# Head-channel tiles turned through DRAM and by 32x32 block transposes on VectorE, in a Mamba-2 layer on 8 cores

### Which function is being tuned?

```python
residual = x
h = x * rsqrt(mean(x * x, -1) + EPS) * norm_w
proj = einsum('bsd,od->bso', h, in_proj_w)       # gate 8192, hidden 8192, B 1024, C 1024, dt 128
hBC = silu(causal_conv(hBC, conv_w, conv_b))     # 4 taps along the tokens, per channel
hid = hBC[..., :D_INNER].reshape(b, s, 128, 64)  # heads x head channels
dt = softplus(dt + dt_bias)
A = -exp(A_log)
D_res = Dp[None, None, :, None] * hid
hid_dt = hid * dt[..., None]
...
Y_diag = einsum('bcijh,bcjhp->bcihp', M, hc)                          # within a chunk of 128 tokens
states = einsum('bclhn,bhcl,bclhp->bchpn', Bh, decay_states, hc)      # what each chunk leaves behind
...
y = (Y_diag + Y_off).reshape(b, S, H_M, P_M)[:, :s] + D_res
yg = y * silu(gate)                              # then a norm per group of 1024 channels
out = einsum('bsd,od->bso', y, out_proj_w)
x = layernorm(x + residual + out)
x = layernorm(x + ffn(x))                        # 512 -> 1376 -> 512, integer weights
```

### What does the change do?

For 62 of the 64 hidden tiles (all but the last two) the eight TensorE transposes are taken out. Silu now writes to a buffer of its own, `feat` (two slots; `conv` goes from three to two), and orders the tokens of those tiles by their quarter within a chunk. SyncE writes the tile, 512 KB, to a DRAM scratch, waits until it has landed, and loads it back with four DMAs of 128 KB, each into 32 partitions of `shuf`, in pieces of 1 KB, so that partition quarters and token quarters are swapped. VectorE then transposes 32x32 blocks of 128x1024 values from `shuf` into PSUM (`turned`, the same two banks), waits for it, and `hidden` reads them in runs of 32. B tiles and the last two hidden tiles are turned as before. SyncE's list is reordered; the size of a DMA scratch given to the compiler is changed too.

```diff
@@ -64,11 +64,14 @@
 N_HID = GROUPS * CH_TILES
 HALVES, PAIRS = N_HID // 4, N_HID // 2
 HALF_CH = 4 * P
+Q = 32
+QUARTERS = P // Q
 HALF_HEADS = HALF_CH // HEAD_DIM
 
 IDLE_START, IDLE_HALF, IDLE_NORM, IDLE_TURN = 18, 7, 18, 4
 SP_STEPS = 8
-RAW_SLOTS, SPLIT_SLOTS, CONV_SLOTS, HS_SLOTS, WO_RAW_SLOTS, WO_SLOTS = 4, 3, 3, 3, 2, 4
+RAW_SLOTS, SPLIT_SLOTS, CONV_SLOTS, HS_SLOTS, WO_RAW_SLOTS, WO_SLOTS = 4, 3, 2, 3, 2, 4
+FEAT_SLOTS, SHUF_SLOTS = 2, 2
 
 
 def is_b(k):
@@ -89,6 +92,21 @@
     return [hid_of(k - lag)] if 0 <= k - lag < N_TILES and not is_b(k - lag) else []
 
 
+def on_pe(m):
+
+    return m >= N_HID - 2
+
+
+def is_turned(k):
+
+    return is_b(k) or on_pe(hid_of(k))
+
+
+def turns(k):
+
+    return len([i for i in range(k + 1) if is_turned(i)])
+
+
 def pair_at(k, lag):
     return [m // 2 for m in hid_at(k, lag) if m % 2]
 
@@ -112,15 +130,15 @@
 
 def mid_jobs(k):
 
-    jobs = [("turn", k - 2 if k > 3 else 0)] * (k >= 3) + [("yt", h) for h in yt_at(k, 1)]
+    jobs = [("turn", i) for i in ([0] if k == 3 else [k - 2]) if k >= 3 and is_turned(i)]
+    jobs += [("yt", h) for h in yt_at(k, 1)]
     jobs += [("past", p) for p in pair_at(k, 5) if p % 4 != 1]
     return jobs + [("gate", h) for h in half_at(k, 4)]
 
 
 def end_jobs(k):
 
-    jobs = [("turn", 1)] * (k == 3)
-    jobs += [("diag", h) for h in half_at(k, 4)] + [("past", p) for p in pair_at(k, 4) if p % 4 == 1]
+    jobs = [("diag", h) for h in half_at(k, 4)] + [("past", p) for p in pair_at(k, 4) if p % 4 == 1]
     jobs += [("c", g) for g in b_at(k, 0)]
     for h in dec_at(k):
         jobs += [("dec", 2 * h), ("dec", 2 * h + 1)]
@@ -140,6 +158,7 @@
 
 def build(nc, x, valid, norm_w, in_w, params, dt_bias, a_log, d_heads, out_w, w_ffn, s_ffn, s_down, out):
     cs_parts = nc.dram_tensor("cs_parts", (PARTS, HEADS, P), BF16).ap()
+    hid_rows = nc.dram_tensor("hid_rows", (SHUF_SLOTS, P, TOKENS), F32).ap()
 
     with ExitStack() as ctx:
         def sb(name, shape, dt=F32, where=ctx):
@@ -190,6 +209,8 @@
         wo_hi = sb("wo_hi", [P, WO_SLOTS, D_MODEL], F32R)
         wo_lo = sb("wo_lo", [P, WO_SLOTS, D_MODEL], F32R)
         conv = sb("conv", [P, CONV_SLOTS, TOKENS])
+        feat = sb("feat", [P, FEAT_SLOTS, TOKENS])
+        shuf = sb("shuf", [P, SHUF_SLOTS, QUARTERS, TOKENS // QUARTERS])
         c_feat = sb("c_feat", [P, 2, P])
         sums = ExitStack()
         a_tok = sb("a_tok", [P, CHUNKS, HEADS], F32, sums)
@@ -243,7 +264,8 @@
         var_col, rstd_ln = cols[:, 48:49], cols[:, 49:50]
 
         proj = [ctx.enter_context(nc.psum_tensor(f"proj{i}", [P, TOKENS], F32)) for i in range(2)]
-        turn_bank = [ctx.enter_context(nc.psum_tensor(f"turn{i}", [P, 512], F32)) for i in range(2)]
+        turned = ctx.enter_context(nc.psum_tensor("turned", [P, TOKENS], F32))
+        turn_bank = [turned[:, 0:512], turned[:, 512:]]
         misc_bank = [ctx.enter_context(nc.psum_tensor(f"misc{i}", [P, 512], F32)) for i in range(2)]
         x_bank = turn_bank + misc_bank
         sums_bank = [misc_bank[1], misc_bank[0]]
@@ -306,6 +328,9 @@
         schi_ready = sem("schi_ready")
         sclo_ready = sem("sclo_ready")
         cb_ready = sem("cb_ready")
+        hid_written = sem("hid_written")
+        shuf_loaded = [sem(f"shuf_loaded{i}") for i in range(SHUF_SLOTS)]
+        swap_ready = sem("swap_ready")
         hs_ready = sem("hs_ready")
         hshi_ready = sem("hshi_ready")
         hslo_ready = sem("hslo_ready")
@@ -455,6 +480,18 @@
                     cs_parts[part].rearrange("(g h) t -> h g t", g=GROUPS)).then_inc(rows_loaded, 16)
             load_flat(0)
 
+            def swap_quarters(m):
+                k, slot = tile_of(m), m % SHUF_SLOTS
+                sp.wait_ge(silu_ready, k + 1)
+                if m >= SHUF_SLOTS:
+                    sp.wait_ge(shuf_loaded[slot], 64 * (m // SHUF_SLOTS))
+                sp.dma_start(hid_rows[slot], feat[:, k % FEAT_SLOTS, :]).then_inc(hid_written, 16)
+                sp.wait_ge(hid_written, 16 * (m + 1))
+                if m >= SHUF_SLOTS:
+                    sp.wait_ge(swap_ready, m - SHUF_SLOTS + 1)
+                rows = hid_rows[slot].rearrange("(a i) (b t) -> b i a t", a=QUARTERS, b=QUARTERS)
+                for b in range(QUARTERS):
+                    sp.dma_start(shuf[b * Q:b * Q + Q, slot, :, :], rows[b]).then_inc(shuf_loaded[slot], 16)
 
             for k in range(N_TILES):
                 if 8 <= k + 4 < N_TILES:
@@ -462,14 +499,18 @@
                 for g in b_at(k, 3):
                     if g:
                         load_flat(g)
-                for h in half_at(k, 5):
-                    for t in range(4 * h, 4 * h + 4):
-                        load_out_tile(t + WO_RAW_SLOTS)
                 for g in b_at(k, 0):
                     if g + 1 < GROUPS:
                         load_c(g + 1)
                 for h in half_at(k, 4):
                     load_gate(h + 1)
+                for lag in (5, 6):
+                    for h in half_at(k, lag):
+                        load_out_tile(4 * h + 2 * (lag - 5) + WO_RAW_SLOTS)
+                        load_out_tile(4 * h + 2 * (lag - 5) + WO_RAW_SLOTS + 1)
+                for m in hid_at(k, 1):
+                    if not on_pe(m):
+                        swap_quarters(m)
 
             for t in range(4 * H2, N_HID):
                 load_out_tile(t)
@@ -707,19 +748,27 @@
                 g, ct = conv_tile(k)
                 act.wait_ge(tile_done, k + 1)
                 if k >= CONV_SLOTS:
-                    act.wait_ge(turn_done, k - CONV_SLOTS + 1)
+                    act.wait_ge(silu_ready, k - CONV_SLOTS + 1)
                 nc.scalar.activation(conv[:, k % CONV_SLOTS, :], proj[k % 2][:, :], ACT.Identity,
                                      scale=tap_col(g, ct, TAPS - 1), bias=bias_col(g, ct)).then_inc(tap_ready, 1)
 
             def silu(k):
                 act.wait_ge(conv_ready, k + 1)
-                ct = conv[:, k % CONV_SLOTS, :]
-                nc.scalar.activation(ct, ct, ACT.Silu).then_inc(silu_ready, 1)
+                if k >= FEAT_SLOTS:
+                    if is_turned(k - FEAT_SLOTS):
+                        act.wait_ge(turn_done, turns(k - FEAT_SLOTS))
+                    else:
+                        act.wait_ge(hid_written, 16 * (hid_of(k - FEAT_SLOTS) + 1))
+                src, dst = conv[:, k % CONV_SLOTS, :], feat[:, k % FEAT_SLOTS, :]
+                if not is_turned(k):
+                    src = src.rearrange("p (c b i) -> p c b i", b=QUARTERS, i=Q)
+                    dst = dst.rearrange("p (b c i) -> p c b i", b=QUARTERS, i=Q)
+                nc.scalar.activation(dst, src, ACT.Silu).then_inc(silu_ready, 1)
 
             def c_first_tap(g):
                 act.wait_ge(c_done, g + 1)
                 if g >= 2:
-                    act.wait_ge(turn_done, (g - 2) * GROUP_TILES + 1)
+                    act.wait_ge(turn_done, turns((g - 2) * GROUP_TILES))
                 src = misc_bank[MISC_JOBS.index(("c", g)) % 2]
                 nc.scalar.activation(c_feat[:, g % 2, :], src[:, TAPS:C_COLS], ACT.Identity,
                                      scale=tap_col(g, 1, TAPS - 1), bias=bias_col(g, 1)).then_inc(c_tap, 1)
@@ -729,7 +778,7 @@
                 nc.scalar.activation(c_feat[:, g % 2, :], c_feat[:, g % 2, :], ACT.Silu).then_inc(c_ready, 1)
 
             def scores_high(g):
-                act.wait_ge(turn_done, g * GROUP_TILES + 1)
+                act.wait_ge(turn_done, turns(g * GROUP_TILES))
                 if g >= 2:
                     act.wait_ge(past_done, 4 * (g - 1))
                 nc.scalar.activation(flat(sc_hi[:, g % 2, 0:4, :]), turn_bank[0][:, :], ACT.Copy)
@@ -1012,24 +1061,39 @@
 
             def hidden(m):
                 h, slot = m // 4, m % HS_SLOTS
-                dve.wait_ge(turn_done, tile_of(m) + 1)
+                own = slice(m % 4 * P, m % 4 * P + P)
                 if m >= HS_SLOTS:
                     dve.wait_ge(hslo_ready, m - HS_SLOTS + 1)
                 if h >= 2:
                     dve.wait_ge(diag_done, h - 1)
                     dve.wait_ge(yt_done, h - 1)
                     dve.wait_ge(sq_ready, h - 1)
-                for c0, c1 in ((0, 4), (4, PRE)):
-                    n = c1 - c0
-                    wt = weight[:, c0:c1, 2 * m:2 * m + 2].unsqueeze(3).to_broadcast([P, n, 2, HEAD_DIM])
-                    src = turn_bank[c0 // 4][:, 0:n * P].rearrange("p (c e d) -> p c e d", c=n, e=2)
-                    nc.vector.tensor_tensor(per_head(hs_f[:, slot, c0:c1, :], True), src, wt, ALU.mult)
-                own = slice(m % 4 * P, m % 4 * P + P)
-                src = per_head(turn_bank[1][:, (PRE - 4) * P:], False)
-                d = d_row[:, 2 * m:2 * m + 2].unsqueeze(2).to_broadcast([P, 2, HEAD_DIM])
-                nc.vector.tensor_tensor(per_head(y[:, h % 2, own], False), src, d, ALU.mult)
-                wt = weight[:, PRE, 2 * m:2 * m + 2].unsqueeze(2).to_broadcast([P, 2, HEAD_DIM])
```

(31 more changed lines are left out.)

### What did one profiled run look like?

One profiled execution on the slowest core, in us unless ns is written; L12 is line 12 of the kernel. 1 busy time (PEld: TensorE's weight loads), 2 busy tenths in 40 slices (PEclk: granted clock), 3 DMA queues, 4 the chain that ended last, 5 costly groups with the idle time before them and its releaser, 6 DMA issues.

```text
span 784.1 us, 12126 instructions; the slowest of 8 cores (780.8 to 784.1 us)
## 1 busy us (share of the span) xinstructions
PE 756.3 (96%) x4390; PEld 650.7 (83%) x4406; DVE 531.9 (68%) x785; ACT 466.9 (60%) x694; POOL 454.4 (58%) x331
## 2 busy tenths in 40 slices
PE   6999999999999999999999999999999999996896
PEld 5878888888888888888888888888888888885784
DVE  2698766676766876686747776686757776678533
ACT  4857566574838465565748575656657484845440
POOL 4533866584846675684838666485658574657300
PEclk9999999999999999999999999999999999999899
DMA  7402023223232204023232214213322323114920
GB/s 199 129 20 74 27 81 101 76 82 94 82 96 82 68 28 149 28 82 94 82 94 81 68 50 128 64 45 93 98 79 81 95 68 95 27 47 121 322 104 14
DMA packets 35003, 67.54 MB, mean 86 GB/s; under 512 B 5096, under 2 KB 5480, under 8 KB 34944
## 3 DMA queue, kind: packets, MB, share of 16 engines
q1 hardware_dynamic: 34944, 66.76, 28.1%
HBM read 66.38 MB, written 0.36 MB: 85 GB/s over the span
## 4 chain that ended last, share of the span: by engine, by line
PE 86%; issue 5%; DVE 5%; DMA 1%; SPq 1%; ACT 1%; POOL 0%; POOLq 0%; DVEq 0%; ACTq 0%
PE proj L1205 50%; PE misc L1205 15%; PE turn L1324 7%; PE misc L1351 4%; PE misc L1368 2%; PE misc L1370 2%; PE misc L1369 2%; DVE conv L943 2%; PE turn L1320 2%; DMA w_raw<-in_w 1%; PE misc L1294 1%; PE misc L1359 1%; PE misc L1342 1%; DVE mix L1040 0%; DVE acc L1091 0%
## 5 line engine op out<-in xcount | busy, mean ns | idle before, releaser
L943 DVE SCALAR_TENSOR_TENSOR conv<-proj,par,conv 128x1023 f32<-128x1023 f32 (+2 forms) x216 | 276.6, 1281 | 127.6 <-ACT conv L711 122.4
L1205 PE MATMUL proj<-h_hi,w_hi 128*128 128x512 f32 x584 | 237.9, 407 | 0.4 <-DVE conv L943 0.4
L1205 PE MATMUL proj<-h_hi,w_lo 128*128 128x512 f32 x584 | 230.9, 395 | 0.0
L1205 PE MATMUL proj<-h_lo,w_hi 128*128 128x512 f32 x584 | 230.7, 395 | 0.0
L538 POOL TENSOR_TENSOR w_lo<-w_raw,w_hi 128x512 fp32r<-128x512 f32 x72 | 94.2, 1308 | 223.9 <-ACT w_hi L662 223.3
L711 ACT ACTIVATE conv<-proj,par 128x1024 f32<-128x1024 f32 x72 | 86.8, 1206 | 137.2 <-PE proj L1205 137.1
L567 POOL TENSOR_TENSOR hs_lo<-hs_f,hs_hi 128x896 fp32r<-128x896 f32 x63 | 134.7, 2138 | 8.4 <-ACT hs_hi L745 7.7
L1205 PEld LDWEIGHTS proj<-h_hi,w_lo 128*128 128x128 f32 x584 | 109.6, 188 | 26.5
L1205 PEld LDWEIGHTS proj<-h_hi,w_hi 128*128 128x128 f32 x584 | 109.8, 188 | 24.1 <-issue 0.8
L1205 PEld LDWEIGHTS proj<-h_lo,w_hi 128*128 128x128 f32 x584 | 109.9, 188 | 21.8
L717 ACT ACTIVATE conv<-conv 128x1024 f32<-128x1024 f32 x72 | 76.3, 1059 | 72.3 <-DVE conv L943 71.7
(11 more groups left out here) (178 smaller groups left out, 1134.1 us busy)
## 6 DMA issues: line engine op xcount, KB each, us to landing
w_raw<-in_w SPq DMA_DIRECT2D x72, 256.0 KB, 4.6
g_raw<-in_w SPq DMA_DIRECT2D x64, 256.0 KB, 4.2
wo_raw<-out_w SPq DMA_DIRECT2D x60, 256.0 KB, 2.9
f_raw<-w_ffn SPq DMA_DIRECT2D x11, 768.0 KB, 11.4
xs<-x SPq DMA_DIRECT2D x4, 512.0 KB, 6.5
w_c<-in_w SPq DMA_DIRECT2D x8, 256.0 KB, 4.9
w_raw<-out_w SPq DMA_DIRECT2D x4, 256.0 KB, 6.6
mix<-in_w SPq DMA_DIRECT2D x1, 256.0 KB, 10.8
```

What stands on the lines that cost most here:

```text
L943: nc.vector.scalar_tensor_tensor(dst[:, back:], src[:, 0:TOKENS - back], tap_col(g, ct, TAPS - 1 - back), dst[:, back:], ALU.mult, ALU.add)\
L1205: ins = nc.tensor.matmul(out_ap, lhs[a](i), rhs[b](i), start=j == 0, stop=j == len(products) - 1)
```

### What were the times without the change?

| | |
|---|---|
| three runs | 791.22, 792.36, 884.64 us |
| the profiled execution: its own time | 786.09 us |
| its span, slowest core | 784.1 us (cores 780.8 to 784.1) |
| granted TensorE clock, mean of each core | 0.987 to 0.993 |
| busy TensorE / VectorE / ScalarE / GpSimd | 756.3 / 531.9 / 466.9 / 454.4 us |
| share of the chain that ended last | TensorE 86%, issue 5%, VectorE 5%, DMA 1% |
| moved by DMA | 67.54 MB, mean 86 GB/s |

### What did the forecast say?

The prediction took TensorE, busy for 96% of the span, to bound the kernel. From 792 us it took off 62 us for the turns and added 33 us for hold-ups, giving 763 us, with a range of 738 to 825 us.

### Did it help?

Slower: a run takes 7.9% more time than it did.

The kernel after the change takes 851.56 us (median; 849.75 to 857.52), the kernel before 791.22 us, run beside it. The ratio is 1.0792 with a 95% interval of 1.0757 to 1.0827 (the two medians alone give 1.076): 7.9% slower, where 763 us had been forecast. Now and then a run of either kernel falls into a slower state in which cores of one die show a lower clock, as in the 884.64 us before; the ratios are of runs outside it.

What follows compares the result with a forecast made beforehand.

Steps and rivals of the forecast that it cites:

- What bounds the kernel is TensorE, and the turns are on the path: TensorE, where the change acts: busy for 96% of the span, projections without gaps, transposes 66.4 us of its busy time.
- The gain is at most 62 us, 1.03 us for each turn: TensorE's transposes: 62 of 64 hidden tiles lose 1.03 us each, at most about 62 us, which would give 730 us.
- The block transpose is 1.3 us, on an engine with room: VectorE: one added pass of 1.3 us per tile, 80 us in all, making it busy for 612 of about 750 us.
- Bandwidth is not short: DMA: traffic doubles from 66.76 MB at 28.1% of the engines to near 60%, so bandwidth is enough.
- The round trip is 9.6 us (silu 1.1, write 3.7, loads 4.8), so two tiles need 16.5 us: From taps to taps two tiles later: silu, write, loads, then transpose 1.3, weighting 1.7 and taps 3.9 us; 16.5 us in all.
- some microseconds in each four tiles: SyncE's list: in-order waits for gate and output weights add some microseconds per four tiles.
- its other side: SyncE reaches the write late, two tiles take 20.6 us, taps stand behind late `hidden`: 830 us; slower by over 2%, chance 0.28.
- About half of the gain is lost: Whole kernel: short steps held up and SyncE's in-order waits give back 33 us of the 62 us gain.

### Why was the prediction wrong?

The main cause of the 7.9%: VectorE has to wait for each tile's round trip through DRAM, and what TensorE needs next from VectorE stands behind that wait in VectorE's list. With the trip left out and everything else kept the kernel took 757.5 us; with the trip made, its 65 MB moved, but VectorE not waiting for it, 766.3 us; with the wait 851.6 us. In ratios to the kernel before, run beside each (0.9637, 0.9734, 1.0792; 1 point is 7.9 us), the traffic costs about 8 us and the wait about 83 us.

TensorE's waits show where the 83 us arise. With the trip made but not waited for, its waits for the taps (three passes of VectorE over a projection, after which TensorE may start the next but one) were 3.1 us, for the convolution of the C channels 1.8 us, and for the low part of the gated output nothing. With the wait they were 19.2, 17.3 and 19.5 us. All three are jobs of VectorE behind the weighting of a late tile. In all TensorE had 61.5 us more without work, and took 22.3 us more for the same 3,910 matmuls, at a lower granted clock.

Step by step, as the prediction put it:

- **What bounds the kernel is TensorE, and the turns are on the path.** Right for the kernel before: with the turns gone and neither trip nor block transposes in their place the time fell to 743.1 us from 786.5 us. After the change TensorE no longer bounds it, with 87% of the span busy and 28% of the chain that ended last.
- **The gain is at most 62 us, 1.03 us for each turn.** Mis-sized, and 62 times 1.03 us are 64 us. The next matmul overlaps the end of the row; from the first transpose to the next matmul it is 0.80 us, 50 us for 62 turns, and 43.4 us were measured. TensorE's busy time did fall by 49.2 us, and its time without work rose by 6.6 us; what of that is due to the new buffers or to the later place of some waits was not tried.
- **The block transpose is 1.3 us, on an engine with room.** Right: 1.26 us, 78 us of busy time. In the kernel without the trip 14 us went when the pass, and silu's wait for it, were taken out.
- **Bandwidth is not short.** Right: the DMA engines are busy for 52% of the span, and the traffic alone costs about 8 us.
- **The round trip is 9.6 us (silu 1.1, write 3.7, loads 4.8), so two tiles need 16.5 us.** This is the step that failed. Silu took the 1.1 us, and the loads 4.7 us to the landing of the last, as forecast. But from the end of the taps to the block transpose it was 13.7 us, the mean of 33 tiles, where 9.6 us had been added up. The write until the first load took 4.5 us, 0.8 more. For 2.3 us silu has ended, but SyncE is still waiting, in the same list, for an earlier landing, for GpSimd's low parts, or for a gate projection: the prediction foresaw "some microseconds in each four tiles" of this (2.3 us a tile are 9.4 us in four), but its sum has no term for it. And 1.0 us passes between the landing and VectorE's start, mostly in tiles for which VectorE is not free yet, also without a term. With 6.9 us of transpose, weighting and taps this makes 20.6 us for two tiles, and the taps did start every 10.42 us, where they had started every 9.58 us. The prediction had named this way as its other side (20.6 us for two tiles, 830 us), with a chance of 0.28 for slower by over 2%. That its 20.6 us is met says less than it seems: the pieces follow each other in VectorE's list, so they add up to nearly two tiles whatever sets them, and 851.6 us is 22 us above its 830.
- **About half of the gain is lost.** Wrong with the step before. The 33 us set down for it became 106 us by the ratios, counted from the kernel with neither turns, trip nor block transposes: 15 us for VectorE's pass, 8 us for the traffic and 83 us for the wait. All of the gain was lost and 60 us more (851.6 against 791.2 us).

That the in-order list of SyncE matters was shown by moving the write and the loads ahead of the other loads: the way from the taps to the block transpose became 11.2 us, VectorE's wait fell from 138.8 to 48.7 us, and the time to 818.3 us. The two-tile sum explains it only in part. By it 2.5 us less would give 1.25 us for each tile, but the taps came only 0.45 us sooner (10.42 to 9.97 us), since VectorE then waited 84.5 us for TensorE's projections, by way of ScalarE's first tap, instead of 30.8 us.

The loop itself (taps, trip, weighting, taps of two tiles later) could not be opened cleanly. With the weighting put behind the taps VectorE's wait for the loads nearly vanished (22 and 18 us), but the kernel took 960 and 896 us, and 887 us or more without any trip as well. There GpSimd waited 232 to 370 us for the high part of the weighted tile, with work for TensorE behind it in its list, against 51 us after the change. So it is shown that waiting for the trip costs 83 us, and by TensorE's waits that the taps are one way of several; how much each way costs in the end was not tried one by one.

The Trainium skill, "DMA: Bandwidth & Descriptors", section "Rules for kernel authors", says to issue a DMA early, compute, and wait for it late. By that rule this case agrees: the same 310 transfers cost about 8 us when nothing waited for them, and about 83 us more when the next job in VectorE's list did.

### What carries over to other kernels?

Here a turn moved off the busiest engine was paid for in latency, and the engine with the fixed list paid for it in everything behind the wait, in the low part of the output and the C channels as much as in the taps. So add up the whole way from producer to consumer, with the time a transfer waits to be issued behind other waits of its queue, and hold it against the slack at the place where the consumer stands. What a removed group of pipelined matmuls is worth is the distance to the next start, not the length of its row. And moving a late job further back is safe only after a look at every list that it feeds.

### What was not expected of the hardware?

A wait costs TensorE more than its length, through its clock. The windows of the kernel after (busy time by engine, granted clock, DMA share, GB/s) around a wait of 2.92 us for `y_lo`, the low part of the gated output, which ended at 378.27 us:

```profile
370.00:375.00 5.00, 5.00 (x34) 4.46 (x32) 0.66 (x1) 3.10 (x8) 5.00 (x4) 1.00 0.81 252
375.00:380.00 5.00, 2.08 (x9) 1.41 (x8) 4.93 (x11) 0.95 (x1) 1.92 (x2) 0.95 0.60 149
380.00:385.00 5.00, 5.00 (x17) 3.92 (x16) 4.96 (x5) 2.67 (x3) 3.01 (x4) 0.70 0.27 104
385.00:390.00 5.00, 3.54 (x28) 3.07 (x27) 4.89 (x9) 0.95 (x1) 3.24 (x2) 1.00 0.42 127
```

After the wait the granted clock is 0.70 in 5 us of unbroken work, a mean of the two levels, 2.4 and 1.2 GHz, and then full again. TensorE's timeline (start, length) shows where it fell and rose:

```profile
378.27 0.50 PE L1432 MATMUL misc<-wo_hi,y_hi 128*128 128x512 f32 x1 [2.92 <-DVE y_lo L1132]
...
379.07 0.40 PE L1432 MATMUL misc<-wo_hi,y_hi 128*128 128x512 f32 x1
...
379.94 0.63 PE L1432 MATMUL misc<-wo_hi,y_hi 128*128 128x512 f32 x1
...
382.93 0.41 PE L1269 MATMUL proj<-h_lo,w_hi 128*128 128x512 f32 x1
```

The first matmuls after the wait are still at full speed, 0.24 us from start to start; from 379.54 to 382.93 us they start 0.42 us apart, and then about 0.24 us again. Over 300 to 700 us the granted clock is 0.96, against 1.00 before the change. For the same 3,910 matmuls TensorE is busy 736.0 us here and 713.7 us with the trip made but not waited for, so up to 22 us of the 83 may be the clock. The Trainium skill, "TensorE: Matmul & The Clock Gate", section "HAM oscillation — how this bites in real kernels", describes matmul bursts with DMA waits between them, in which the clock falls in the wait and each new burst begins at the lower rate. The trace agrees in that the clock is lower behind a wait, with 0.70 in the 5 us after it, but not in when: here the burst began at the full rate and fell to the lower one 1.3 us later.

The three orders with the weighting behind the taps show how finely such lists are set. Without the trip, the same work took 17% more time (886.8 against 757.5 us) with the weighting behind the taps, some 4 us later in VectorE's list, and its high part behind silu in ScalarE's, though no engine was busy for more than 85% of the span.
